# A recurrent kernel's first blocks: setup order, filler products and load/store order changed

### What is the reference?

```python
# x (32, 512, 512), cond (32, 512), weight, Wx, Wh (512, 512), b (512)
def layer0(x, y, weight):                     # modulated product
    ys = y / sqrt(512)
    d = rsqrt(einsum('bi,io->bo', ys * ys, weight * weight) + 1e-8)
    return einsum('bsi,io->bso', x * ys[:, None, :], weight) * d[:, None, :]

def layer1(x, h0, Wx, Wh, b):                 # recurrence over 512 steps
    xw = einsum('ntd,dh->nth', x, Wx) + b
    h = h0
    for t in range(512):
        h = tanh(xw[:, t] + h @ Wh)
    return all h

x = x + layer0(x, cond, weight)
x = x + layer1(x, cond, Wx, Wh, b)
```

### What does the change do?

In the setup, VectorE makes the steps of d, the low parts of w0 and the Wx scale in another order, and TensorE's cross-partition maximum for Wx comes after the first column of low-weight products; ScalarE puts the absolute sums of block 1's rows behind the first high parts. VectorE turns one half group less before step 0. In block 0 the filler products (keep_clock) after steps 0, 1 and 2 are gone, a bound's sum comes after the step's products, and the tables of side work, the order on GpSimd and the order of some layer 1 products differ. In all blocks the first store of a block is issued ahead of the next load. The filler of the last block reads another tile of the same shape.

```diff
@@ -211,8 +211,7 @@
         TURN_IN_EARLY_AT = {0: ((2, 3, 0),), 3: ((2, 3, 1),), 11: ((3, 0, 1),), 12: ((3, 1, 0),), 13: ((3, 1, 1),),
                             15: ((3, 2, 1),)}
         TURN_IN_LATE_AT = {10: ((3, 0, 0),), 14: ((3, 2, 0),)}
-        BOUND_EARLY_AT = {9: ((3, 1),), 10: ((3, 2),), 12: ((3, 3),), 13: ((3, 5),), 14: ((3, 7),)}
-        BOUND_LATE_AT = {8: ((3, 0),), 12: ((3, 4),), 13: ((3, 6),)}
+        BOUND_EARLY_AT, BOUND_LATE_AT = {9: (3, 1), 10: (3, 2), 12: (3, 3), 13: (3, 5), 14: (3, 7)}, {8: (3, 0), 12: (3, 4), 13: (3, 6)}
         BOUND_SUM_AT = {11: 3}
         X_ABS_AT = {0: ((3, 0),), 1: ((3, 1),), 3: ((3, 2),), 7: ((3, 3),)}
         X_SCALE_AT = {0: ((2, 0),), 1: ((2, 1),), 2: ((2, 2),), 5: ((2, 3),)}
@@ -222,21 +221,19 @@
 
 
 
-        FIRST_SUM_AT = {3: ((0, 0),), 4: ((0, 1),), 9: ((1, 0),), 10: ((1, 1),), 11: ((2, 0),), 12: ((2, 1),), 15: ((3, 0),)}
-        FIRST_TURN_OUT_EARLY_AT = {10: ((0, 1),), 11: ((1, 0),), 12: ((1, 1),), 13: ((2, 0),), 14: ((2, 1),)}
-        FIRST_TURN_OUT_LATE_AT = {7: ((0, 0),)}
-        FIRST_SCALE_OUT_EARLY_AT = {6: ((0, 1),), 7: ((1, 1),), 8: ((2, 1),), 9: ((3, 1),)}
-        FIRST_SCALE_OUT_LATE_AT = {5: ((0, 0),), 6: ((1, 0),), 7: ((2, 0),), 8: ((3, 0),)}
-        FIRST_TURN_IN_EARLY_AT = {0: ((1, 2, 0),), 1: ((1, 3, 1),), 2: ((2, 1, 0),), 3: ((2, 2, 1),), 4: ((2, 3, 0),),
-                                  5: ((2, 3, 1),), 15: ((3, 2, 0),)}
-        FIRST_TURN_IN_LATE_AT = {0: ((1, 2, 1), (1, 3, 0)), 1: ((2, 0, 0), (2, 0, 1)), 2: ((2, 1, 1), (2, 2, 0)), 11: ((3, 0, 0),),
+        FIRST_SUM_AT = {3: ((0, 0),), 4: ((0, 1),), 8: ((1, 0),), 10: ((1, 1),), 11: ((2, 0),), 12: ((2, 1),), 15: ((3, 0),)}
+        FIRST_TURN_OUT_EARLY_AT, FIRST_TURN_OUT_LATE_AT = {5: ((0, 0),), 11: ((1, 0),), 12: ((1, 1),), 14: ((2, 0),)}, {5: ((0, 1),), 14: ((2, 1),)}
+        FIRST_SCALE_OUT_EARLY_AT = {6: ((0, 0),), 8: ((1, 1),), 9: ((2, 0),), 10: ((3, 1),)}
+        FIRST_SCALE_OUT_LATE_AT = {6: ((0, 1),), 7: ((1, 0),), 9: ((2, 1), (3, 0))}
+        FIRST_TURN_IN_EARLY_AT = {0: ((1, 1, 1),), 1: ((1, 3, 0),), 2: ((2, 0, 1),), 3: ((2, 2, 0),), 4: ((2, 2, 1),),
+                                  7: ((2, 3, 0),), 13: ((3, 0, 0),), 15: ((3, 2, 0),)}
+        FIRST_TURN_IN_LATE_AT = {0: ((1, 2, 0), (1, 2, 1)), 1: ((1, 3, 1), (2, 0, 0)), 2: ((2, 1, 0), (2, 1, 1)), 7: ((2, 3, 1),),
                                  13: ((3, 0, 1), (3, 1, 0)), 14: ((3, 1, 1),), 15: ((3, 2, 1),)}
-        FIRST_BOUND_EARLY_AT = {4: ((2, 0),), 5: ((2, 3),), 6: ((2, 6),), 10: ((3, 1),), 12: ((3, 3),), 13: ((3, 5),), 14: ((3, 7),)}
-        FIRST_BOUND_LATE_AT = {4: ((2, 1), (2, 2)), 5: ((2, 4), (2, 5)), 6: ((2, 7),), 9: ((3, 0),), 10: ((3, 2),), 12: ((3, 4),),
-                               13: ((3, 6),)}
+        FIRST_BOUND_EARLY_AT = {4: (2, 0), 5: (2, 2), 6: (2, 3), 7: (2, 5), 8: (2, 7), **BOUND_EARLY_AT}
+        FIRST_BOUND_LATE_AT = {4: (2, 1), 6: (2, 4), 7: (2, 6), **BOUND_LATE_AT}
         FIRST_BOUND_SUM_AT = {5: 2, 11: 3}
-        FIRST_X_ABS_AT = {0: ((2, 1),), 2: ((2, 2),), 3: ((2, 3),), 5: ((3, 0),), 6: ((3, 1),), 7: ((3, 2),), 8: ((3, 3),)}
-        FIRST_X_SCALE_AT = {3: ((1, 0),), 4: ((1, 1), (1, 2)), 5: ((1, 3),), 6: ((2, 0),), 9: ((2, 1),), 10: ((2, 2),), 11: ((2, 3),)}
+        FIRST_X_ABS_AT = {0: ((2, 1),), 2: ((2, 2),), 3: ((2, 3),), 5: ((3, 0),), 6: ((3, 1), (3, 2)), 7: ((3, 3),)}
+        FIRST_X_SCALE_AT = {3: ((1, 0),), 4: ((1, 1), (1, 2)), 5: ((1, 3),), 8: ((2, 0),), 9: ((2, 1),), 10: ((2, 2),), 11: ((2, 3),)}
         FIRST_X1_HIGH_AT = {7: 0, 8: 1, 9: 2, 10: 3}
         FIRST_XS_HIGH_AT = {0: ((1, 0),), 1: ((1, 1), (1, 2)), 2: ((1, 3),), 11: ((2, 0),), 12: ((2, 1),), 13: ((2, 2),), 14: ((2, 3),)}
 
@@ -246,8 +243,8 @@
                         (2, 2), (2, 3), (3, 2), (3, 3)]
 
         LAYER1_AT = {8 + s: LAYER1_ORDER[2 * s:2 * s + 2] for s in range(8)}
-        FIRST_LAYER1_AT = {9: [(0, 0), (1, 0)], 10: [(2, 0), (0, 1), (1, 1)], 11: [(2, 1), (0, 2)], 12: [(1, 2), (0, 3)],
-                           13: [(1, 3), (3, 0), (3, 1)], 14: [(2, 2), (2, 3)], 15: [(3, 2), (3, 3)]}
+        FIRST_LAYER1_AT = {9: LAYER1_ORDER[0:2], 10: LAYER1_ORDER[2:5], 11: LAYER1_ORDER[5:7], 12: LAYER1_ORDER[7:9],
+                           13: LAYER1_ORDER[9:12], 14: LAYER1_ORDER[12:14], 15: LAYER1_ORDER[14:16]}
 
         block = ctx.enter_context(nc.Block())
 
@@ -306,9 +303,9 @@
             def block_body(i, load_next):
                 if not i_is(i, 0):
                     store(i - 1, 1)
+                store(i, 0)
                 if load_next:
                     load(i + 4)
-                store(i, 0)
 
             for n in range(1, STAGES):
                 load(n)
@@ -378,16 +375,17 @@
                     return
                 if i_is(i, 0):
                     x1_sum(1, 0, 1)
+                    x1_low(1, 0, 1)
+                    x1_sum(1, 1, 1)
+                    x1_low(1, 1, 1)
                     scale_in(2, 0, 0)
-                    x1_sum(1, 1, 1)
-                    x1_low(1, 0, 1)
                     x1_sum(1, 2, 1)
-                    x1_low(1, 1, 1)
                     x1_sum(1, 3, 1)
                     x1_low(1, 2, 1)
+                    scale_in(2, 1, 0)
                     x1_low(1, 3, 1)
-                    for grp in range(1, NG):
-                        scale_in(2, grp, 0)
+                    scale_in(2, 2, 0)
+                    scale_in(2, 3, 0)
                     for grp in range(NG):
                         xs_low(2, grp)
                     return
@@ -625,25 +623,24 @@
                 xs_low(2)
                 xs_low(3)
                 dve.wait_ge(scale_part[W0], UP_PART)
+                d_step(0)
                 w0_low(0)
-                d_step(0)
+                scale_step(WX, 0)
+                d_step(1)
                 w0_low(1)
-                d_step(1)
-                scale_step(WX, 0)
+                scale_step(WX, 1)
+                d_step(2)
                 w0_low(2)
-                d_step(2)
-                scale_step(WX, 1)
+                scale_step(WX, 2)
+                d_step(3)
                 w0_low(3)
-                d_step(3)
-                scale_step(WX, 2)
+                d_step(4)
                 bound(0, 6)
-                d_step(4)
+                d_step(5)
                 scale_step(WX, 3)
-                d_step(5)
-                scale_step(WX, 4)
                 d_step(6)
-                scale_step(WX, 5)
-                scale_step(WX, 6)
+                for k in range(4, 7):
+                    scale_step(WX, k)
                 bound(0, 7)
                 dve.wait_ge(d_part, 7)
 
@@ -682,7 +679,7 @@
                     if k < 2:
                         bound(1, 6 + k)
                 turn_whole(1, 0)
-                turn_whole(1, 1)
+                turn_in(1, 1, 0)
 
             def turn_in(n, grp, half):
 
@@ -806,7 +803,8 @@
                     for later, grp, half in turn_in_early.get(s, ()):
                         if i + later < NBLK:
                             turn_in(i + later, grp, half)
-                    for later, k in bound_early.get(s, ()):
+                    if s in bound_early:
+                        later, k = bound_early[s]
                         if i + later < NBLK:
                             bound(i + later, k)
                     last = i_is(i, NBLK - 1) and s == STEPS - 1
@@ -833,7 +831,8 @@
                     for later, grp, half in turn_in_late.get(s, ()):
                         if i + later < NBLK:
                             turn_in(i + later, grp, half)
-                    for later, k in bound_late.get(s, ()):
+                    if s in bound_late:
+                        later, k = bound_late[s]
                         if i + later < NBLK:
                             bound(i + later, k)
 
@@ -961,19 +960,19 @@
                         w_abs_sum(WH, wh_raw, wh_lo, k)
                     act.wait_ge(bias_in, NQ * 16)
                     a.activation(table_warm[:], bias_t[:], ACT.Tanh)
-                    x_abs_sum(1, 0)
                     act.wait_ge(scale_part[WX], UP_PART)
                     wx_high(0)
                     wx_high(1)
-                    x_abs_sum(1, 1)
                     x1_high(0, 0, 0)
                     wx_high(2)
                     wx_high(3)
                     x1_high(0, 1, 0)
+                    x_abs_sum(1, 0)
+                    x1_high(0, 2, 0)
+                    x_abs_sum(1, 1)
+                    x1_high(0, 3, 0)
                     x_abs_sum(1, 2)
-                    x1_high(0, 2, 0)
                     x_abs_sum(1, 3)
-                    x1_high(0, 3, 0)
                     for k in range(FC):
                         wx_scale(k)
                     act.wait_ge(scale_part[WH], UP_PART)
@@ -1035,7 +1034,7 @@
 
 
                 for k in range(FC):
-                    mm(mm_ps[k][:], w0_hi[:, k, 0:P], wx_hi[:, k, :], start=True, stop=True)
```

(12 more changed lines are left out.)

### What did one profiled run look like?

One profiled execution on the slowest core, in us unless ns is written; L12 is line 12 of the kernel. 1 busy time (PEld: TensorE's weight loads), 2 busy tenths in 40 slices (PEclk: granted clock), 3 DMA queues, 4 the chain that ended last, 5 costly groups with the idle time before them and its releaser, 6 DMA issues.

```text
span 1160.3 us, 48639 instructions
## 1 busy us (share of the span) xinstructions
PE 1145.7 (99%) x19676; PEld 762.9 (66%) x19676; DVE 1029.5 (89%) x4443; ACT 754.3 (65%) x2861; POOL 597.6 (52%) x502
## 2 busy tenths in 40 slices
PE   8999999999999999999999999999999999999997
PEld 5466666666666666666666666666666666666664
DVE  7989899999888999889999898998998989988887
ACT  6976666666666666666666666666666666666542
POOL 0366555555655556555455555455555555565420
PEclk9999999999999999999999999999999999999999
DMA  9223323123323123323223323223323222311111
GB/s 208 50 57 75 75 58 74 41 56 75 75 57 75 45 51 75 75 57 75 50 46 74 75 57 75 56 46 69 75 57 75 60 48 62 75 26 34 39 39 38
DMA packets 140192, 73.45 MB, mean 63 GB/s; under 512 B 7232, under 2 KB 138432, under 8 KB 139968
## 3 DMA queue, kind: packets, MB, share of 16 engines
q1 hardware_dynamic: 139040, 70.22, 27.3%
q10 hardware_dynamic: 928, 0.13, 0.1%
HBM read 36.77 MB, written 33.55 MB: 61 GB/s over the span
## 4 chain that ended last, share of the span: by engine, by line
PE 94%; ACT 2%; DVE 1%; SPq 1%; DMA 1%; issue 0%; ACTq 0%; DVEq 0%
PE rec_ps L1225 21%; PE mm_ps L1077 18%; PE mm_ps L1079 18%; PE mm_ps L1078 18%; PE rec_ps L1206 18%; DMA x_rows<-in_x_dram 1%; DVE pre_hi L754 1%; ACT h_parts L891 0%; SPq L276 0%; DVE pre L762 0%; SPq L292 0%; PE mm_ps L1162 0%; PE mm_ps L1152 0%; PE mm_ps L1156 0%; SPq L268 0%
## 5 line engine op out<-in xcount | busy, mean ns | idle before, releaser
L891 ACT ACTIVATE h_parts<-pre 128x64 f16<-128x64 f32 x1024 | 253.9, 248 | 388.8 <-DVE pre L762 384.6
L1206 PEld LDWEIGHTS rec_ps<-h_parts,wh_lo 128*128 128x128 f16 x8192 | 279.0, 96 | 128.8 <-ACT h_parts L891 18.0
L754 DVE SCALAR_TENSOR_TENSOR pre_hi<-rec_ps,downs,xw 128x64 f32<-128x64 f32 x1022 | 243.0, 279 | 88.6 <-PE rec_ps L1225 72.6
L1225 PE MATMUL rec_ps<-h_parts,wh_hi 128*128 128x64 f16 x8192 | 321.0, 193 | 0.0
L1206 PE MATMUL rec_ps<-h_parts,wh_lo 128*128 128x32 f16 x8192 | 286.8, 177 | 1.4 <-ACT h_parts L891 0.4
L1225 PEld LDWEIGHTS rec_ps<-h_parts,wh_hi 128*128 128x128 f16 x8192 | 270.1, 97 | 0.0
L771 DVE TENSOR_TENSOR h_parts<-h_ps,h_parts 128x64 f16<-128x64 f32 x1022 | 219.0, 216 | 29.3 <-ACT h_ps L892 5.2
L762 DVE SCALAR_TENSOR_TENSOR pre<-rec_ps,downs,pre_hi 128x64 f32<-128x64 f32 x1022 | 238.4, 275 | 0.0
L338 POOL TENSOR_TENSOR xs<-x_t,ys_unit 128x512 f32<-128x512 f32 x120 | 152.3, 1270 | 147.2 <-ACT x_t L872 147.2
L344 POOL TENSOR_TENSOR xs_lo<-xs,xs_hi 128x512 f16<-128x512 f32 x124 | 143.3, 1157 | 152.5 <-ACT xs_hi L851 152.5
L892 ACT ACTIVATE h_ps<-pre 128x64 f32<-128x64 f32 x1024 | 212.8, 208 | 0.0
(11 more groups left out here) (128 smaller groups left out, 1057.1 us busy)
## 6 DMA issues: line engine op xcount, KB each, us to landing
out_dram<-y_rows SPq DMA_DIRECT2D x252, 128.0 KB, 2.4
x_rows<-in_x_dram SPq DMA_DIRECT2D x124, 256.0 KB, 5.4
x_rows<-in_x_dram SPq DMA_DIRECT2D x8, 128.0 KB, 4.0
w_raw<-in_L_cond_weight_dram SPq DMA_DIRECT2D x8, 128.0 KB, 4.6
wx_raw<-in_L_cond_Wx_dram SPq DMA_DIRECT2D x4, 256.0 KB, 6.9
wh_raw<-in_L_cond_Wh_dram SPq DMA_DIRECT2D x4, 256.0 KB, 9.6
out_dram<-y_rows SPq DMA_DIRECT2D x4, 64.0 KB, 1.7
out_dram<-y_rows SPq DMA_DIRECT2D x6, 32.0 KB, 1.6
```

The lines of the kernel that those rows point to most:

```text
L754: v.scalar_tensor_tensor(out=pre_hi[:, HALVES[half]], in0=rec_ps[half][:, :, 0, 0:B], scalar=first_down[:] if i_is(n, 0) else wh_down, in1 ...
L891: a.activation(h_parts[:, HALVES[half], 0, :], pre[:, HALVES[half]], ACT.Tanh).then_inc(h_hi_ready[half], 1)
L1206: mm(rec_ps[half][:, m % 2, 1, 0:B], wh_lo[:, k, cols(m)], h_parts[:, k, 0, :], start=(m % 2 == 0 and k == 0), stop=False, skip_group_chec ...
L1225: last = mm(rec_ps[half][:, m % 2, :, 0:B], wh_hi[:, k, cols(m)], h_parts[:, k, :, :], start=False, stop=(m % 2 == 1 and k == FC - 1), ski ...
```

### What were the times without the change?

| | before |
|---|---|
| median of 3 runs | 1162.19 us (1162.16 to 1162.32) |
| profiled execution, its own time | 1162.16 us |
| span in the profile | 1160.3 us |
| mean granted clock of TensorE | 0.997 |
| TensorE matmul busy | 1145.7 us (99%) |
| VectorE busy | 1029.5 us (89%) |
| ScalarE busy | 754.3 us (65%) |
| GpSimd busy | 597.6 us (52%) |
| share of TensorE in the chain that ended last | 94% |

### What was predicted before the run?

The prediction took TensorE as full from past step 3 to the end, so only the start of its steady stream could move the time: 1162.2 + 1.4 (setup) + 1.0 (clock) = 1164.6 us, range 1162.6 to 1167.2.

### What happened to the run time?

New time over old: 1.0053, so slower.

The kernel after took 1168.08 us (median of 5 runs, 1166.21 to 1172.57) against 1162.32 us (median of 5 runs): 5.76 us more. The ratio estimated from all runs is 1.0053, with a 95% interval of 1.0032 to 1.0076, about 3.7 to 8.8 us. It also spreads more, over 6.4 us where the kernel before spread over 0.7 us in its five. The profiled execution is one of the long ones (1172.24 us, span 1169.8 us against 1160.3 us), so the 9.5 us between the spans show each loss at the size it had in a long run, and the medians of the experiments give the typical one.

The account below looks back on a forecast made before the run.

Parts of the forecast that it names:

- the load after the store, the moved turns and the moved bounds: Past the setup: the load has about 2 us of slack, and nothing is counted for these three changes.
- The clock: Steps 0 to 4 of block 0: TensorE about half busy without filler; a clock fall costs up to 2 us, 1.0 counted.
- The setup: Before step 0: the Wx scale comes near 28.9 us, Wx starts at about the old 28.82, step 0 about 1.4 us late.

### Why was the prediction wrong, and where it was right?

The prediction said 1164.6 us, 2.4 us slower, in a range of 1162.6 to 1167.2 us. Slower was right; the measured 1168.08 us is 5.76 us slower, more than double, and outside the range. Its sum was 1.4 us for a late start of step 0, 1.0 us for the clock without the filler, and nothing for the load order and the moved side work.

**Main cause.** Three parts of the change each make TensorE wait or run slowly in the first 100 us, and the rest of the kernel can't make that good because TensorE is full from then on. Taken alone on the kernel before: no filler in block 0, 2.14 us; the new side work of block 0, 1.77 us; the store ahead of the load, 0.94 us; the setup's order, no difference that the runs can tell (-0.10 us, interval about 1 us either way). They sum to 4.75 of 5.76 us. The filler's loss is the largest by the median, though its interval (0.9 to 3.0 us) overlaps that of the side work (0.7 to 2.8 us), and it is a loss of clock: without the filler the granted clock falls to 0.50 within steps 1 to 3, and eight products after step 3 take 3.60 us instead of 1.89 us.

**The step that failed: the load after the store, the moved turns and the moved bounds were counted as nothing.** They cost 2.7 us taken alone. In the full change with the filler put back, which leaves these parts and the setup's order, the kernel was 4.07 us over the one before (1167.06 against 1162.99 us); in its trace 0.67 us of that was there by step 0, 2.0 us came with the side work and 1.5 us with the load. The step had two parts:

- The load was said to have about 2 us of slack, with no row behind it. With the order alone changed, something like it holds in block 1: the load is issued at 110.25 us and needed at 122.10 us, 11.85 us later, and ScalarE doesn't wait. It doesn't hold in block 0, whose tables turn the second output group, for which the first store waits, at step 12 and not at step 10. There the load of block 4 goes from 58.63 us to 78.54 us and is needed 7.9 us later, at 86.47 us; its last part is there after 9.3 us. Its four parts land a median 6.6 us after issue (5.2 us for the loads of the kernel before in this stretch), and ScalarE waits 1.33 us for them, with the next tanh behind that wait. Behind the setup, only this one load of the kernel is late.
- The tables were read as moving turns and bounds. They also move the scaling of layer 0's outputs. Of its four chunks of 128 features, numbered from 0, the last half of chunk 1 is scaled 2.8 us later (66.19 for 63.38 us) and that of chunk 2 4.0 us later (69.96 for 65.97 us). GpSimd also has an input scaling of 1.27 us ahead of the sum of chunk 2 now, which holds it up for a further 0.7 us at most, and ScalarE keeps its high parts at steps 8 and 9. With the side work alone changed, ScalarE waits 1.22 and 2.56 us there and delays the tanh of steps 9 and 10: 0.22 us late up to step 8, the kernel is 2.84 us late at step 10 and 2.2 us from step 13 on. Both of ScalarE's waits, for the rows and for the sums, are of one kind: an engine that runs in order has side work whose input moved while its own place in the order did not.

**The clock: mechanism right, size too small.** The prediction held that the filler pays nothing back, that TensorE would be half busy and that the clock would fall, and it counted 1.0 us with up to 2. Measured, it is 2.14 us taken alone, and in the trace of that kernel 0.42 us from step 0 to step 3 plus 1.88 us up to step 4. The 1.0 us was half of the price of up to 2 us that it named, for a fall that it left open. With the filler put back in the full change the clock stayed at 1.00 in these steps, none of the 2.59 us that the kernel after loses between steps 0 and 4 was lost, and the median fell by 1.7 us. The Trainium skill, "TensorE: Matmul & The Clock Gate", section "What's actually happening", says that the gate gives one of two rates, 1.2 or 2.4 GHz, by how busy TensorE has been. The trace agrees: stretches stand at 0.50 or 1.00, and values between (0.56, 0.80) are stretches in which it switched.

**The setup: direction right, size too large.** Step 0 was to start 1.4 us late and was 0.57 us late in the kernel after, 0.43 us with the setup alone changed, too little for the runs to tell from nothing. It was luck that this term, too large, and that of the clock, too small, add up to 2.4 us where the two parts alone cost 2.04 us. The Wx scale came at 27.91 us and not near 28.9, so Wx began 0.72 us sooner than before instead of at the same time, which pays for the absolute sum that had run ahead; what is left are mainly gaps of 0.64 and 0.21 us, less one of 0.35 us that the kernel before had there.

**What stays open.** The parts alone leave 1.0 us of 5.76, which is within what the intervals allow, and the load order is dearer in company (2.24 against 0.94 us). Which piece of the side work costs what was read from a trace and not run apart, and the moved bounds were not tried alone. In the profiled execution of the kernel after, the wait for rows was 2.56 us: the four stores ahead of the load took 3.63 us to issue against 2.10 us where only the order was changed, and after that wait the clock fell a second time and cost 1.3 us (7.60 to 8.88 us late). In the shortest run with the filler put back the wait was 1.67 us, and the clock held. The five runs with the filler put back point the same way, since the two at a mean clock of 1.000 took 1166.2 us and the two at 0.998 took 1168.58 and 1169.61 us. No trace of a long and a short run of the same kernel was compared, so the second fall as the source of the spread is argued, and why the stores issued more slowly isn't known.

### What carries over to other kernels?

Products that nobody reads can be worth their time: before taking such filler out, look at the engine's busy share without it, and price the next dense burst at half clock. When a table of side work moves a producer, follow its product through every engine to the consumer's place in its own order; a recurrence pays for each wait that stands ahead of its next step. Slack of a transfer is to be worked out in the block where the schedule is different, the first, and not in the steady ones.

### What did the runs show of the hardware?

TensorE's clock fell to 0.50 without any long idle time. In the kernel with only the filler out it had been busy 0.64 of 2.00 us and then 0.95 of 2.00 us, with no single gap over 1.36 us; in the kernel before, 1.82 of 2.00 us kept it at 1.00. Later, in the kernel after, one gap of 2.05 us between stretches that were full was followed by a fall too:

```profile
92.00:94.00 2.00, 0.99 (x5) 0.26 (x3) 0.83 (x4) 0.00 (x0) 0.90 (x1) 1.00 0.39 72
94.00:96.00 2.00, 0.96 (x25) 0.96 (x26) 0.80 (x3) 1.88 (x8) 0.00 (x0) 0.75 0.00 0
96.00:98.00 2.00, 2.00 (x15) 0.98 (x13) 1.53 (x8) 1.52 (x8) 1.27 (x1) 0.50 0.50 113
```

One slack stretch alone did not bring it down: with only the side work changed, TensorE was busy 0.74 of 2.00 us with one gap of 1.26 us, between full stretches, and the clock stayed at 1.00.

```profile
68.00:70.00 2.00, 0.74 (x7) 0.15 (x3) 1.72 (x9) 1.78 (x6) 1.30 (x2) 1.00 1.16 230
```

The fall in the setup isn't fixed: in the trace of the kernel before the clock is 0.50 from 34 to 37 us, and in that with the setup's order alone changed it is 1.00 there. One trace of each was kept, so whether the order or chance decides it is open.

```profile
34.00:35.00 1.00, 1.00 (x5) 0.28 (x3) 1.00 (x5) 0.79 (x4) 0.00 (x0) 1.00 0.00 0
```
